# A graph layer's prologue: ScalarE scales the normalised rows, the row search compares integers, the order check and a padding memset move, seven small loads change queue

### What does this kernel compute?

```
xn  = (x - mean(x)) / sqrt(var(x) + 1e-5)              # per row
g   = relu(segment_sum((xn @ W_rel[r])[src, type], dst) + xn @ W_self + bias)
m   = a linear attention over the rows of xn (W_qkv, W_out)
x   = x + g + m
out = x + shared MLP(layernorm(x)) + top-2 of 4 small experts(layernorm(x))
```

### What does the change do?

Five edits, all in the prologue:

- `ln_scale` on DVE keeps the reciprocal and adds one small instruction, nbias = -mean x rstd (128 x 7). The 7 scalings of a chunk move into `ln_hi` on ACT, as activations Identity(x * rstd + nbias), in place. ACT then waits for its own 7 before the copy to 16 bits.
- The search's comparison reads the integers; the conversion (L863) is gone.
- The order check moves on DVE from before `ln_stats(3)` to after `ln_scale(3)`.
- The padding memset moves from DVE (between the windows and `ln_stats(4)`) to POOL, right behind `ln_pool(2)`.
- The load of `heads` and the six pieces of the edge list's ending move from SP's queue (between x chunks 1 and 2) to the head of ACT's queue.

```diff
 @block.sync
             ln_in(0)
             ln_in(1)
-            with nc.allow_non_contiguous_dma(reason="the first edge of each row"):
-                sp.dma_start(heads[0:ROWS - 1, :], dst.rearrange("(r c) -> r c", c=ROW)[1:ROWS, 0:1])\
-                  .then_inc(s["next_in"], 16)
-            for k, (own, full) in enumerate(((dst_g, dst), (src_g, src), (typ_g, etype))):
-                sp.dma_start(own[HALVES - 1:HALVES, 0:ENDING], ...)
-                sp.dma_start(own[HALVES - 1:HALVES, ENDING:HALF], ...)
             ln_in(2)
             ln_in(3)
 @block.gpsimd
             for c in range(1, NC_P):
                 ln_pool(c)
+                if c == LAST_X:
+                    pool.wait_ge(s["lo_ready"], c + 1)
+                    pool.memset(xc[c][96:P, :, :], 0.0).then_inc(s["pad_made"], 1)
+                    pool.wait_ge(s["pad_made"], 1)
 @block.scalar
+            (the seven small loads, first in the queue)
             act.wait_ge(s["idx_ready"], 6)
             def ln_hi(c):
+                own = xc[c % XBUFS]
+                act.wait_ge(s["ln_scaled"], c + 1)
+                for j in range(CH):
+                    ins = act.activation(own[:, j, :], own[:, j, :], ACT.Identity, bias=nbias[:, c % 2, j:j + 1],
+                                         scale=rstd[:, c % 2, j:j + 1])
+                ins.then_inc(s["xn_ready"], 1)
                 act.wait_ge(s["xn_ready"], c + 1)
 @block.vector
             def ln_scale(c):
                 dve.wait_ge(s["sd_ready"], c + 2)
                 ln_link(dve.reciprocal(rstd[:, c % 2, :], rstd[:, c % 2, :]))
                 dve.wait_ge(s["dve_p"], ln_links["n"])
-                for j in range(CH):
-                    ins = dve.tensor_scalar(own[:, j, :], own[:, j, :], mv[:, c % 2, j, 0:1],
-                                            rstd[:, c % 2, j:j + 1], ALU.subtract, ALU.mult)
-                ins.then_inc(s["xn_ready"], 1)
+                dve.scalar_tensor_tensor(nbias[:, c % 2, :], mv[:, c % 2, :, 0], -1.0, rstd[:, c % 2, :], ALU.mult,
+                                         ALU.mult).then_inc(s["ln_scaled"], 1)
             row_f = srcf_g[:, 0:ROW]
-            link(dve.tensor_copy(row_f, row_f.bitcast(I32)))
-            link(dve.tensor_scalar(row_f, row_f, anchor, None, ALU.is_lt, ALU.add,
+            link(dve.tensor_scalar(row_f, row_f.bitcast(I32), anchor, None, ALU.is_lt, ALU.add,
                                    accum_out=ec[hv, 5:6]))
             ln_stats(2)
             ln_scale(1)
-            (the order check)
             ln_stats(3)
             ln_scale(2)
             (the windows)
-            dve.wait_ge(s["lo_ready"], LAST_X + 1)
-            dve.memset(xc[LAST_X][96:P, :, :], 0.0).then_inc(s["pad_made"], 1)
             ln_stats(4)
             ln_scale(3)
+            (the order check)
```

More of the change, by code:

```diff
@@ L223, in build @@
         rstd = sb("rstd", [P, 2, CH])
+        nbias = sb("nbias", [P, 2, CH])
         heads = sb("heads", [P, 1], I32)
@@ L258, in build @@
         names = """search_in consts_in x_in0 x_in1 x_in2 x_in3 weights_in mixing_in bias_in rel_in0 rel_in1 pad_made edges_pad
-            rows_in next_in tail_in order_done ln_done sd_ready xn_ready hi_ready lo_ready tab_out0 tab_out1 tab_out2 tab_out3 rf_ready rf_wide
+            rows_in next_in tail_in order_done ln_done ln_scaled sd_ready xn_ready hi_ready lo_ready tab_out0 tab_out1 tab_out2 tab_out3 rf_ready rf_wide
             row_ready row_got start_ready spans_ready places_made edges_got edges_kf srcf_ready turned turned_k turned_s prep_dve
@@ L614, in _ @@
         def _(act):
+            with nc.allow_non_contiguous_dma(reason="the first edge of each row"):
+                act.dma_start(heads[0:ROWS - 1, :], dst.rearrange("(r c) -> r c", c=ROW)[1:ROWS, 0:1])\
+                  .then_inc(s["next_in"], 16)
+            for k, (own, full) in enumerate(((dst_g, dst), (src_g, src), (typ_g, etype))):
+                act.dma_start(own[HALVES - 1:HALVES, 0:ENDING], full[E - ENDING:E].rearrange("(a c) -> a c", a=1))\
+                  .then_inc(s["tail_in"], 16)
+                act.dma_start(own[HALVES - 1:HALVES, ENDING:HALF], c_pad[k:k + 1, 0:HALF - ENDING])\
+                  .then_inc(s["tail_in"], 16)
             act.wait_ge(s["idx_ready"], 6)
@@ L826, in ln_scale @@
             def ln_scale(c):
-                own = xc[c % XBUFS]
                 dve.wait_ge(s["sd_ready"], c + 2)
@@ L870, in _ @@
             ln_scale(1)
[L873 to L879, removed]
             ln_stats(3)
@@ L890, in _ @@
                 link(dve.scalar_tensor_tensor(win[hv, j, BWD:FWD], is_bwd, none, fwd[:, BWD:FWD], ALU.mult, ALU.add))
-            dve.wait_ge(s["lo_ready"], LAST_X + 1)
-            dve.memset(xc[LAST_X][96:P, :, :], 0.0).then_inc(s["pad_made"], 1)
             ln_stats(4)
             ln_scale(3)
+            dve.wait_ge(s["next_in"], 16)
+            link(dve.memset(steps[:, ROW - 1:ROW], 0.0))
+            link(dve.tensor_tensor(steps[:, 0:ROW - 1], rows[:, 1:ROW], rows[:, 0:ROW - 1], ALU.subtract))
+            link(dve.tensor_tensor(steps[0:ROWS - 1, ROW - 1:ROW], heads[0:ROWS - 1, :],
+                                   rows[0:ROWS - 1, ROW - 1:ROW], ALU.subtract))
+            link(dve.tensor_reduce(ec[0:ROWS, 0:1], steps, AX.X, ALU.min))
+            dve.tensor_scalar(bad[0:ROWS, 0:1], ec[0:ROWS, 0:1], 0.0, None, ALU.is_lt).then_inc(s["order_done"], 1)
             link(dve.memset(half_c[hv, 4:5], FAR))
```

### What did one profiled run look like?

How to read it: one execution, slowest core, us unless ns; L and a number is a source line. 1 busy time by engine, 2 the same in 40 slices (tenths; PEclk the granted TensorE clock), 3 DMA queues, 4 the chain that set the end, 5 groups by cost and what they waited for, 6 DMA issues and landing times.

```text
span 2341.0 us, 53372 instructions
## 1 busy us (share of the span) xinstructions
PE 1988.8 (85%) x18206; PEld 1629.0 (70%) x18206; DVE 1268.4 (54%) x4442; ACT 683.9 (29%) x1713; POOL 1713.7 (73%) x1789
## 2 busy tenths in 40 slices
PE   0268878879888889998898898899999898898897
PEld 0256657657666667777787787787777787787786
DVE  6766545654564555465465465455454555545543
ACT  1322222222232232333233233233233333332332
POOL 3477777777777777777777777777777777777771
PEclk9979999999999999999999999999998999999998
DMA  7555444444444444444444444444444444444441
GB/s 214 190 155 146 138 129 137 143 131 130 145 140 128 138 143 125 136 125 122 126 136 121 126 136 121 127 137 122 125 136 121 127 131 126 126 129 128 126 128 37
DMA packets 158303, 310.49 MB, mean 133 GB/s; under 512 B 37682, under 2 KB 100635, under 8 KB 157774
## 3 DMA queue, kind: packets, MB, share of 16 engines
q0 software_dynamic: 82832, 228.83, 34.4%
q1 hardware_dynamic: 73725, 78.47, 10.3%
q10 hardware_dynamic: 1508, 0.02, 0.0%
HBM read 275.24 MB, written 31.96 MB: 131 GB/s over the span
## 4 chain that ended last, share of the span: by engine, by line
PE 58%; POOL 15%; issue 9%; DVE 8%; DMA 6%; ACT 2%; DVEq 0%; POOLq 0%; ACTq 0%; SPq 0%
PE bank L1365 15%; POOL ring L537 15%; PE bank L1384 14%; PE bank L1387 7%; DMA ring<-table,idx_now 4%; PE bank L1379 4%; PE bank L1501 3%; PE bank L1480 2%; DVE hot L1011 2%; PE bank L1407 2%; PE bank L1496 1%; PE bank L1526 1%; DVE s_lo L1030 1%; PE bank L1523 1%; PE bank L1524 1%
## 5 line engine op out<-in xcount | busy, mean ns | idle before, releaser
L537 POOL DMA_INDIRECT ring<-table,idx_now x1715 | 1667.0, 972 | 515.9 <-issue 483.3
L1365 PE MATMUL bank<-hot,ring 128*128 128x256 f16 (+10 forms) x9408 | 784.7, 237 | 184.4 <-DMA ring<-table,idx_now 84.3
L1365 PEld LDWEIGHTS bank<-hot,ring 128*128 128x128 f16 x9408 | 675.7, 99 | 261.6 <-DVE hot L1011 96.6
L1011 DVE TENSOR_SCALAR hot<-iota,key_now,hot_v 128x272 f16<-128x272 f16 (+8 forms) x1723 | 514.2, 350 | 20.8 <-PE bank L1365 1.7
L1384 PE MATMUL bank<-wr,s_hi 128*128 128x256 f16 x3136 | 370.7, 278 | 0.0
L1384 PEld LDWEIGHTS bank<-wr,s_hi 128*128 128x128 f16 x3136 | 314.6, 100 | 59.3 <-issue 13.1
L685 ACT ACTIVATE s_hi<-bank 128x512 f16<-128x512 f32 x392 | 212.0, 593 | 283.1 <-PE bank L1365 280.7
L1030 DVE SCALAR_TENSOR_TENSOR s_lo<-s_hi,bank 128x512 f16<-128x512 f16 x392 | 250.4, 679 | 30.1 <-ACT s_hi L685 28.2
L1039 DVE SCALAR_TENSOR_TENSOR u_g<-bank,x_g 128x256 f32<-128x256 f32 x49 | 20.6, 421 | 315.4 <-PE bank L1387 315.4
L1387 PE MATMUL bank<-wr,s_lo 128*128 128x256 f16 x1568 | 187.2, 273 | 0.0
L1387 PEld LDWEIGHTS bank<-wr,s_lo 128*128 128x128 f16 x1568 | 153.4, 98 | 17.8
(11 more groups left out here) (228 smaller groups left out, 2021.3 us busy)
## 6 DMA issues: line engine op xcount, KB each, us to landing
ring<-table,idx_now POOLq DMA_INDIRECT x1715
work<-table SPq DMA_DIRECT2D x49, 128.0 KB
xnt_d<-work SPq DMA_DIRECT2D x49, 128.0 KB
xnt_g<-xnt_d SPq DMA_DIRECT2D x49, 128.0 KB
q2nt_d<-work SPq DMA_DIRECT2D x49, 128.0 KB
work<-q2nt_d SPq DMA_DIRECT2D x49, 128.0 KB
x_g<-x SPq DMA_DIRECT2D x48, 128.0 KB
u_d<-u_g SPq DMA_DIRECT2D x48, 128.0 KB
```

The source lines that it names most:

```text
L537: pool.indirect_dma_start(ring[:, b, :], None, own, bass.IndirectOffsetOnAxis(ap=idx_now[:, parity, b:b + 1], axis=0), oob_is_err=False)\
L1011: dve.tensor_scalar(hot[:, b % OH, 0:w], iota16[:, lo * R:hi * R], key_now[:, b:b + 1], hot_v[:, b % BLOCKS:b % BLOCKS + 1], ALU.is_equal, ...
L1365: last = mm(banks[2 * (q % 2) + h][:, (l - q * BANK_N) * R:(r - q * BANK_N) * R], ring[:, b, part * D + h * P:part * D + (h + 1) * P], hot ...
```

### How fast was the old version?

| what | value |
|---|---|
| median of 3 runs | 2344.6 us (2341.38 to 2349.25) |
| the profiled execution's own time | 2342.61 us |
| its span, first to last instruction | 2341.0 us |
| mean granted TensorE clock | 0.95 of full speed |
| busy share of the span | PE 85%, POOL 73%, DVE 54%, ACT 29% |
| DMA | 310 MB, 133 GB/s on average |

### What was predicted before the run?

PE waits for gathers that start after the prologue, where DVE and POOL exclude each other. A schedule ended POOL's last subtraction 11.9 us earlier: 2342.6 to 2330.7, median 2.0 above that execution, predicted 2332.5 us, range 2324 to 2342.

### Did it help?

The kernel now needs 0.6% less time.

The changed kernel takes 2327.5 us (median of 6 runs, 2322.0 to 2330.6), the kernel before 2342.2 (6 runs, 2338.9 to 2349.3; three of them are those under "Time and profile before"). The ratio is 0.994, 95% interval 0.9924 to 0.9956: 10 to 18 us less. Predicted were 2332.5 within 2324 to 2342, and a gain of 12.1; by the two medians it is 14.6. The profiled execution took 2324.85 us with a span of 2323.3, at a mean granted clock of 0.944 against 0.95 before.

A forecast was written before the change was run, and what follows sets the result against it.

The forecast's parts named there:

- Scaling: Prologue: seven scalings on ACT take 3.55 us a chunk (2.15 to 4.26), against 2.35 on DVE with POOL idle.
- Search and loads: Prologue start: conversion of 3.99 us goes, comparison stays 2.17; moved small loads let fetched rows land at 21.5.
- 1 to 3 at the end: Search: if tiny instructions behind the comparison miss POOL's start, chunk 1 is 3.8 us later, costing 1 to 3 finally.
- the order check and the lock are what is late: Before chunk 4: order check to 47.6, spans meeting POOL's chunk 3 until 52.4; ACT waits 47.2 to 55.9.
- a load 8.4 from issue to landing: Prologue schedule: duration assumed for a load, 8.4 us.
- the five issues that the prediction let end at 41.3: ACT's queue after chunk 2's copy: five bias issues, with ACT's next instruction at 41.3.
- rival 3: Prologue: ACT's pace decides, statistics wait for loads; 9.5 us later, 2352 us in total; chance 0.07.
- Rival 2: Prologue: DVE's two-input pieces wait behind subtractions, three on the path, 10.7 us; total 2341; chance 0.2.
- To the end: After the prologue: a table store that lands earlier moves gathers, weight loads and all that follows by as much.
- The sum: Whole kernel: POOL's chunk 6 ends 11.9 us earlier, 2342.6 becomes 2330.7; median 2.0 above that execution, predicted 2332.5.

The follow-up runs named there:

- The kernel in the accumulating form: Changed kernel with scalings back on DVE in the form that also writes a sum, without the multiplication (table not normalised): 2334.1 us, ratio 0.9957.
- its second (0.9936 to 0.9995): The changed kernel run again, nothing altered, against the kernel before: 2334.4 us, ratio 0.9965.
- the last kernel: Changed kernel with edges fetched behind chunk 3's subtraction, column loads and source-number conversion behind chunk 6's copy: 2330.3 us, ratio 0.9941.

### Why was the prediction right, and where only by luck?

The schedule beside what was measured (the ends of POOL's subtractions, us):

| step | predicted | measured |
|---|---|---|
| scaling of a chunk on ACT | 3.55 | 3.55 |
| fetched rows land | 21.5 | 21.84 |
| comparison from integers | 2.17 | 2.17 |
| chunks 0, 1, 2 | 27.65, 37.1, 42.9 | 27.76, 36.90, 43.28 |
| memset on POOL ends | 44.6 | 44.93 |
| chunk 3 | 50.9 | 56.21 |
| statistics 5 and their aggregation end | 55.4 | 55.7 |
| chunks 4, 5, 6 | 65.0, 72.8, 78.4 | 65.23, 72.64, 77.80 |
| first gather | about 90 | 90.08 |

- **Scaling.** The 3.55 us held to the hundredth, its parts nearly: one activation takes 0.587 in place of 0.61, and by that each overlaps its neighbour by 0.09 in place of 0.12 (an estimate from 7 x 0.587 and 3.55). No table load stands between square root and Identity: the profile counts 98 of them, as before. Chunk 0 is indeed later than before (27.76 against 26.05), and the gain comes later, where DVE's scalings stood beside subtractions. The kernel in the accumulating form shows that at the mark this was the exclusion. The Trainium skill (SBUF — State Buffer, Who interferes with whom) has the rule: a DVE instruction with two inputs from SBUF contends with a GpSimd one that reads it, and so can a plain tensor_scalar, but not the form that writes out its accumulator. The traces here agree: 3.41 for one column (L896), 2.89 for seven of the accumulating form, beside POOL as alone.
- **Search and loads.** Both terms held, but the first by 0.14 us: L873 got in just before POOL began. Where it missed, in the experiments on the conversion and the small loads, the mark came 1.3 to 2.1 later, inside the "1 to 3 at the end" that the prediction gave this case.
- **Chunk 3 and statistics 5: right number, wrong reason.** The prediction said that "the order check and the lock are what is late" and counted on "a load 8.4 from issue to landing". In the trace the spans were done at 47.3 without meeting POOL, since POOL's chunk 3 had not begun: ACT stood 8.05 us on one column load, in place of the five issues that the prediction let end at 41.3. DVE then waited 5.37 for x chunk 5, which took 15.69: it was issued at 36.93, 4 us earlier than its buffer had come free before, into the middle of the edge fetch, and the two experiments that move the fetch show that this made it late (5.9 and 6.2 with the fetch behind it). The price of 8.4 was too low even by the trace of before: that row is the median of two loads, and x chunk 5 alone took 10.4 there. Two terms were mis-sized, 8.4 for 15.7 and 41.3 for 47.0, and a lock that did not happen stood in for them. That they came to the same 55 is luck. The experiment with the column loads moved has the lock (L903, 2.72) and still waits for the load (2.74), with the same mark. DVE free before x landed is the sign that the prediction gave for rival 3; it appeared, and the kernel was faster all the same, because the load landed near the time at which the prediction had DVE free.
- **The locks.** Rival 2 feared three of them on the path. They happen (3.41, 3.21, the subtraction of 5.62) but are covered by the late load or by ACT's work on a neighbouring chunk. In the padding and order check experiments one falls on the path (3.46 and 3.15).
- **To the end.** The first gather's shift and the total's go together: against before -12.4 and -14.6 for the change, -5.6 and -4.8 with the scaling back, -8.8 and -8.9 with the scaling alone, +3.8 and +2.8 with it twice. Of all 13 comparisons 12 have the gather's shift inside the 95% interval of the total; with the conversion back it is just outside (-10.3 against -8.9, -9.6 to -5.1). The widest gaps, both on few runs, are -7.4 and -12.0 with the fetch behind chunk 1 and -10.8 and -15.3 with the small loads back. That fits a PE that waits for the prologue's end; the weight loads move with the gathers, so it does not tell the two apart.
- **The sum.** 2330.7 and the 2.0 of the median make 2332.7, not 2332.5; nothing hangs on it.
- **The parts don't add.** Taken back one at a time, the edits cost 6.9 + 2.7 + 3.9 + 2.1 + 1.3 = 16.9 us of the mark, against 12.5 for all. In the last four some short instruction falls behind a subtraction (nbias, L909, L874, L873). That such waits are shared is the likely reason and is not shown. The prediction's sum was a schedule and not a list of savings, and so did not count them twice. Of the totals only those with the scaling back, with the conversion back and with the scaling twice stand clear of the changed kernel's first interval, and only the last of them of its second (0.9936 to 0.9995); the smaller parts rest on the marks, one execution each.

What stays open: why the last column load holds ACT's queue for 8.05 us. Busy DMA engines alone are not the reason: issued behind chunk 6 it took 0.49 to 0.85 us, and the 0.85 came with the engines fully busy (from 70.60 to 71.45 in the last kernel). In every kernel that issues it while the edge fetch is under way it takes 2.5 to 8.05 us, and in the four that issue it after the fetch has landed 0.49 to 0.85 (0.82 in the kernel before); only that the two go together is shown.

### What carries over to other kernels?

An instruction's own time is a poor price where two engines exclude each other: 3.55 us on a third engine beat 2.35 us on the excluded one, because the latter was 4 to 6 in company. Lay the edits out as one schedule with each queue's order, and ask at every small two-input instruction whether the other engine starts before it; a margin of 0.1 us can be worth 2. Where an earlier step issues a load earlier, look at what that load then shares the DMA engines with before using its old duration, and take that load's own duration, not a median over several.

### What was not expected of the hardware?

A load of 896 KB, issued at the same moment, took 5.9 us to land with the edge fetch behind it and 15.7 in the middle of it. A column load of 1 KB held ACT's queue for 8.05 us in the changed kernel, against 0.82 before. An instruction of 128 x 7 elements took 3.21 us beside a subtraction, and 0.17 without. The comparison with an accumulator took 2.17 us from integers as from floats, and beside POOL as alone.
